# Mamba on one core: four PSUM copies per unit go from ScalarE to VectorE, and two uses of a PSUM bank swap strides

**Trace summary.** The page is one execution under the profiler, slowest core; times in us unless marked ns, Lnnn a source line. Parts: engine busy times, 40 slices in busy tenths (PEclk is TensorE's granted clock), DMA queues, the critical chain, the costliest instruction groups (busy, mean ns, idle before and its releaser), DMA issues. The chain is left out here.

```text
span 2994.1 us, 47171 instructions
## 1 busy us (share of the span) xinstructions
PE 2388.4 (80%) x15384; PEld 1375.9 (46%) x15385; DVE 1794.9 (60%) x2682; ACT 1287.4 (43%) x2469; POOL 893.3 (30%) x821
## 2 busy tenths in 40 slices
PE   4688878541999607999999999999999997599960
PEld 2566666430555304444444444444444444465540
DVE  2677677771899645666666666666666663443333
ACT  2888888410222111555555555455555544122210
POOL 1688788626333362000000000000000000350016
PEclk8799888755999856999999999999999999699985
DMA  5232322321111113222222222222232221221113
GB/s 185 69 98 93 94 86 94 127 82 45 33 35 35 39 44 113 83 68 88 83 83 78 67 88 83 83 80 73 81 89 78 78 60 47 73 85 43 42 51 94
DMA packets 255037, 228.32 MB, mean 76 GB/s; under 512 B 24401, under 2 KB 222610, under 8 KB 254610
## 3 DMA queue, kind: packets, MB, share of 16 engines
q1 hardware_dynamic: 213282, 193.67, 21.3%
q10 hardware_dynamic: 33392, 15.61, 1.8%
q0 software_dynamic: 8192, 16.79, 1.8%
HBM read 136.93 MB, written 89.08 MB: 75 GB/s over the span
## 5 line engine op out<-in xcount | busy, mean ns | idle before, releaser
L1897 ACT ACTIVATE at_prob<-at_T 128x512 f32<-128x512 f32 x1024 | 555.9, 595 | 639.4 <-PE at_T L1810 432.9
L1965 DVE TENSOR_REDUCE at_part<-at_S 128x2 f32<-128x1024 f32 x512 | 625.4, 1224 | 156.3 <-PE at_S L1785 145.1
L1798 PE MATMUL at_T<-at_Qm,at_KL 32*128 32x512 f32 (+3 forms) x1536 | 403.5, 506 | 2.0 <-ACT at_prob L1897 2.0
L1785 PE MATMUL at_S<-at_KL,at_Q 32*128 32x512 f32 (+3 forms) x1536 | 348.0, 536 | 36.3 <-DVE at_part L1965 35.8
L1798 PE MATMUL at_T<-at_Qm,at_KR 32*128 32x512 f32 (+3 forms) x1280 | 345.6, 509 | 0.0
L1727 POOL COPY at_qe<-at_qe 128x508 f32<-128x508 f32 x128 | 77.7, 607 | 864.9 <-ACT at_qe L1923 864.9
L1963 DVE TENSOR_TENSOR at_S<-at_S,a_slab 128x400 f32<-128x400 f32 (+4 forms) x320 | 154.2, 482 | 292.5 <-PE at_S L1785 276.7
L372 POOL TENSOR_TENSOR all_XN<-mb_h,mb_Crep 128x1024 f32<-128x1024 f32 x128 | 301.2, 2367 | 81.7 <-DVE mb_h L569 79.2
L1883 PE MATMUL at_AC<-at_prob,a_Vg 128*32 128x512 f32 x2048 | 272.5, 604 | 0.0
L1785 PE MATMUL at_S<-at_KR,at_Q 32*128 32x512 f32 (+3 forms) x1280 | 264.6, 494 | 5.9 <-DVE at_part L1965 5.9
L1785 PEld LDWEIGHTS at_S<-at_KL,at_Q 32*128 32x128 f32 x1536 | 125.3, 186 | 242.2 <-issue 126.7
(11 more groups left out here) (257 smaller groups left out, 4116.4 us busy)
## 6 DMA issues: line engine op xcount, KB each, us to landing
skew<-at_qe SPq DMA_DIRECT2D x128, 400.0 KB, 4.0
a_slab<-skew SPq DMA_DIRECT2D x128, 400.0 KB, 3.5
mb_Crep<-mamba_bc SPq DMA_DIRECT2D x128, 256.0 KB, 3.2
e_xs<-ffn_rows ACTq DMA_DIRECT2D x174, 64.0 KB, 1.7
ffn_outs<-e_o SPq DMA_DIRECT2D x174, 64.0 KB, 1.6
mb_Brep<-mamba_bc SPq DMA_DIRECT2D x40, 256.0 KB, 3.6
ffn_rows<-all_zero SPq DMA_DIRECT2D x18, 512.0 KB, 5.3
f_w<-in_L_ffn_W_dram SPq DMA_DIRECT2D x2, 2048.0 KB, 11.2
```

What stands on the lines that cost most here:

```text
L1785: last = pe.matmul(out[:, a - lo:b - lo], Q[strip(h), y % 2, L * P:(L + 1) * P], K[strip(h), y % 2, a:b], start=True, stop=True, skip_grou ...
L1798: last = pe.matmul(out[:, a:b], K[strip(h), y % 2, kt * P:(kt + 1) * P], Qm[strip(h), x % 2, a:b], start=first, stop=True, skip_group_chec ...
L1897: nc.scalar.activation(prob[:, g % NPROB, :], T[:, m % 3, :], ACT.Exp).then_inc(s["t_done"], 1)
L1965: dve.tensor_reduce(part[:, q % 2, half, h:h + 2], S[:, n % 2, :, :], AX, ALU.max, negate=True).then_inc(s["s_done"], 1)
```

**Starting point.**

- time, median of 3 runs (lowest to highest): 2993.22 us (2987.33 to 2997.67)
- profiled execution, its own time / its span: 2995.9 us / 2994.1 us
- busy over the whole span: PE, VectorE, ScalarE, GpSimd: 80%, 60%, 43%, 30%
- busy in 350 to 400 us: PE, VectorE, ScalarE, GpSimd: 40.16, 35.91, 43.58, 40.33 us of 50
- busy in 450 to 500 us: PE, VectorE, ScalarE, GpSimd: 42.35, 34.66, 44.46, 42.25 us of 50

**Reference program.**

```python
xz = x @ W_in
x_e, z = jnp.split(xz, 2, axis=-1)
xc = silu(conv(x_e) + conv_b)                       # 4 taps, per channel
x_dbl = xc @ W_x                                    # 64 for delta, 16 for B, 16 for C
delta = softplus(x_dbl[..., :64] @ W_dt + b_dt)
deltaA = exp(delta[..., None] * A)
deltaB_x = delta[..., None] * Bmat[:, :, None, :] * xc[..., None]
H = scan along the tokens: H[l] = deltaA[l] * H[l-1] + deltaB_x[l]
y = jnp.einsum('bldn,bln->bld', H, Cmat) + xc * D
y = y * silu(z)
out = x + y @ W_out
```

**Patch.** VectorE instead of ScalarE copies z0, z1, y0 and y1 out of PSUM, each after the scan of the stride in `USES`. The gated output is turned in stride 11 and copied in 12; the inputs are turned in 13 and copied in 14. The waits follow.

```diff
-    USES = (("conv0", 0, "act", 2), ("z0", 1, "act", 2), ("conv1", 3, "act", 5), ("z1", 4, "act", 5),
+    USES = (("conv0", 0, "act", 2), ("z0", 1, "dve", 2), ("conv1", 3, "act", 5), ("z1", 4, "dve", 5),
             ("dbl", 6, "act", 7), ("bt", 6, "act", 7), ("dt0", 8, "dve", 10), ("dt1", 8, "dve", 10),
-            ("ut0", 11, "dve", 12), ("ut1", 11, "dve", 12), ("y0", 13, "act", 14), ("y1", 13, "act", 14),
+            ("y0", 11, "dve", 12), ("y1", 11, "dve", 12), ("ut0", 13, "dve", 14), ("ut1", 13, "dve", 14),
             ("out", 15, "dve", 16))
...
-                    elif kind in ("z0", "z1"):
-                        if v:
-                            act.wait_ge(s["silu_ok"], v)
-                        nc.scalar.copy(pre[:, C + int(kind[-1]), :], bank(kind, v)).then_inc(s["act_free"], 1)
...
-                    else:
-                        c = int(kind[-1])
-                        if v:
-                            act.wait_ge(s["g_ok"], plan.use["out", v - 1] + 1)
-                        nc.scalar.copy(ygT[:, c, :], bank(kind, v)).then_inc(s["act_free"], 1)
 
                 def silu(v):
+                    act.wait_ge(*emptied("conv1", v))
                     act.wait_ge(*emptied("z1", v))
...
+                def take(kind, v):
+
+                    c = int(kind[-1])
+                    dve.wait_ge(s["g_ok"], plan.use[kind, v] + 1)
+                    if kind in ("z0", "z1"):
+                        if v:
+                            dve.wait_ge(s["silu_ok"], v)
+                        out = pre[:, C + c, :]
+                    else:
+                        if v:
+                            dve.wait_ge(s["g_ok"], plan.use["out", v - 1] + 1)
+                        out = ygT[:, c, :]
+                    dve.tensor_copy(out, bank(kind, v)).then_inc(s["dve_free"], 1)
...
-                    v = plan.unit("turned_inputs", t - 12)
+                    for kind, v in plan.emptied_at(t, "dve"):
+                        if kind in ("z0", "z1", "y0", "y1"):
+                            take(kind, v)
+                    v = plan.unit("turned_inputs", t - 14)
```

More of the change, by code:

```diff
@@ L429, in take @@
                         nc.scalar.copy(rows[:, v % 2, :], bank(kind, v)[0:R + 2 * NS, :]).then_inc(s["act_free"], 1)
-                    elif kind == "bt":
+                    else:
                         nc.scalar.copy(BT[:, v % 2, :, :], bank(kind, v)[:, 0:TILES * NS].rearrange(
                             "p (a n) -> p a n", n=NS)).then_inc(s["act_free"], 1)
-                    else:
-                        c = int(kind[-1])
-                        if v:
-                            act.wait_ge(s["g_ok"], plan.use["out", v - 1] + 1)
-                        nc.scalar.copy(ygT[:, c, :], bank(kind, v)).then_inc(s["act_free"], 1)
                 def silu(v):
+                    act.wait_ge(*emptied("conv1", v))
                     act.wait_ge(*emptied("z1", v))
```

**Effect.** The edit cost 2.1% of the run time.

| | before | changed |
|---|---|---|
| median of 4 runs (lowest to highest) | 2995.44 us (2987.33 to 2997.9) | 3058.84 us (3055.96 to 3059.85) |
| span of the profiled execution | 2994.1 us | 3054.2 us |
| start of silu for units 1 and 7 | 108.14, 471.54 us | 110.12, 528.12 us |
| from silu of unit 6 to silu of unit 7 | 60.94 us | 71.42 us |

The ratio is 1.0209, 95% interval 1.0197 to 1.0221: slower by 63.4 us. The forecast was 3029 us with a range up to 3046. The span grew by 60.1 us, and 56.6 us of it (528.12 - 471.54) had gathered before the last silu.

The account below looks back on a forecast made before the run. ScalarE was taken as busiest, but the order behind scans as decisive: silu's delay made 5 to 6 us a unit, less 0 to 1 of relief, times 7, about +36 us, giving 3029 us, range 3004 to 3046.

Parts of the forecast that it names:

- Late silu: ScalarE, units 1 to 7: silu waits for z1, copied after scan 5, and moves 5.7 us; nearly all of this stays.
- 36 us forecast: Whole run: 5 to 6 us a unit, some net relief elsewhere of 0 to 1, times 7 units: about +36 us.
- some net relief elsewhere of 0 to 1: Rest of each unit, outside the silu wait: 0 to 1 us net gain, set against 5 to 6 us a unit.
- Turned inputs behind scan 14: ScalarE, stride 15: inputs copied after scan 14 come 4.6 us later, some 2 to 3 after the gain; later waits swallow most.
- a gain ahead of it: Scans 12 to 14 start about 2 us sooner, less 1.3 us of copies, as PE no longer stops for u.
- ScalarE's 18.9 us less work: ScalarE, 8 units: four copies of about 0.59 us per unit come off, 18.9 us in all.
- the way to 2974 us: Rival: ScalarE is the limit, slack takes up waits, the copies' 18.9 us come off; faster by over 0.3% had chance 0.12.
- VectorE's additional work: VectorE takes over four copies per unit at 0.64 us each; which scan a copy stands behind matters more than its length.

**Why the prediction was wrong in size and right in direction.**

**Main cause.** VectorE copies z1 behind the scan of its stride, and that scan waits for other work. So silu on ScalarE starts late, and TensorE, whose next matmuls read silu's output, stops for about 4.5 us in the middle of a dense stretch. With the two z copies moved ahead of the scans of their strides, still on VectorE, and nothing else altered, the time went from 3058.84 to 2998.32 us, against 2998.02 us for the kernel before, measured beside it. The loss has two parts. With the changed kernel's TensorE fed throwaway matmuls during its wait, silu stayed as late but the time was 3020.6 us: 38 us came back with TensorE's clock, and the other 23 us (3020.6 - 2998.0) are what silu's lateness costs when that clock is up.

The split is not exact. With the z copies ahead of the scans, TensorE still fell to half clock later in the unit, among the matmuls ahead of softplus (granted clock 0.66 in 424 to 430 us); in the fed kernel it did not (1.00 in 440 to 444.3 us). So part of the 38 us can be more than the change had taken. Feeding TensorE in the kernel before was not run.

**Late silu: right, somewhat too large.** The prediction let silu wait until 415.0 for a copy that it had had at 409.3, and put the delay at 5.7 us a unit for 7 units. The trace of the changed kernel shows waits of 5.7 to 6.5 us ahead of silu, 44.4 us over units 1 to 7. But of the 36 us forecast only some 23 remained with the clock up. "From there to softplus ScalarE had almost no idle time, so nearly all of this stays" was too strict. ScalarE no longer spends 9.4 us on the z copies themselves, and a later silu also meets later inputs: its idle time ahead of softplus in units 1 to 7, 11.8 us before, was 3.5 us once TensorE's clock was held up. Two errors partly cancelled, by luck: this term was some 13 us too large, and the one left out, below, was 38 us.

ScalarE's ledger, from one profiled execution of each kernel, comes near this. Take the kernel with z on ScalarE and the rest changed (span 3001.3 us) as the start, and add up ScalarE's own lines, unit 0 included:

| | z on ScalarE | changed | changed, TensorE fed for the length of the wait |
|---|---|---|---|
| idle ahead of silu | 0.5 us | 45.3 us | 45.8 us |
| idle ahead of softplus | 23.4 us | 40.5 us | 9.7 us |
| the z copies | 9.2 us | 0 | 0 |
| sum | 33.1 us | 85.8 us | 55.5 us |
| more than the first | | 52.7 us | 22.4 us |
| the same with ScalarE's other waits in the Mamba part | | 55.1 us | 15.0 us |
| longer span than the first | | 52.9 us | 18.2 us |

The sums agree with the spans to about 3 us. The execution that they start from was the slowest of its kernel, whose median time is 2996.18 us; by medians the two differences are 62.7 and 24.4 us.

**The step that failed: the sum left out TensorE.** The prediction gave the wait ahead of silu to ScalarE and VectorE, and set "some net relief elsewhere of 0 to 1" against it. It did not follow silu's other reader. TensorE's line of `dbl` needs silu, it stands in order ahead of `bt`, the sums and `dt`, and softplus needs `dt`. Before, TensorE reached it without a gap and four matmul instructions took 1.88 us. Changed, it idled 4.50 us and they took 3.70 us, at a granted clock of 0.50 (1.2 GHz). From there to the end of the next transposes, what had taken 6.2 us took 12.1 us at or near half clock. Over the run, the matmuls of `dbl` rose from 16.9 to 28.7 us and ScalarE's idle time ahead of softplus from 19.6 to 40.5 us. Not every unit paid alike: in units 1 and 2 only the matmuls of `dbl` were slow (3.43 and 3.53 us) and softplus waited 2.2 us, in units 3 to 7 it waited 5.8 to 5.9 us.

The Trainium skill, page "TensorE: Matmul & The Clock Gate", section "HAM oscillation — how this bites in real kernels", describes a wait that recurs in every tile and lets the engine start each next tile throttled. The trace agrees: behind each of the eight waits for silu, the four matmul instructions of `dbl` took 3.29 to 3.70 us, against 1.88 us in units 1 to 7 before, without a wait. From silu to silu, units 4 to 7 took 71.4 to 71.6 us instead of about 61, and 64.8 to 65.0 us with the wait filled.

**Turned inputs behind scan 14: right.** The prediction had ScalarE begin its weighing of the turned u 4.6 us later, some 2 to 3 us after a gain ahead of it, and later waits swallow most of that. With that part of the change alone, ScalarE began it 25.8 us after softplus in the strides around 390 us, against 23.2 us before: 2.6 us later. ScalarE's waits ahead of the convolution copies, which come next, fell from 30.3 to 20.1 us over the run. Alone, that part of the change took 2996.18 us against 2998.02 us, a ratio of 0.9995 (0.9986 to 1.0005). TensorE's stops ahead of turning u and the gated output went from 58.3 + 11.1 us in all to 25.1 + 26.1 us, some 18 us less. That this pays for the later inputs is not shown apart; the time shows that the two sides balance.

**ScalarE's 18.9 us less work: never arrived.** That was the way to 2974 us. ScalarE's busy time fell from 1287.4 to 1268.2 us, as counted. Even with silu on time again the kernel took 2998.32 us, the same as before, because waits took the place of the copies: ScalarE waited 47.2 us for the turned inputs, where it had waited 7.7 us for them, 27.1 us for the turned output and copied that for 9.3 us; ahead of silu it waited 6.8 us, where it had copied z for 9.4 us. ScalarE had the highest busy share of the Mamba part, but the time is made by who waits for whom in a stride.

**VectorE's additional work: no cost of its own.** Copies of 21 us in all were added (10.9 for z, 10.1 for y), and the kernel that keeps them all but copies z ahead of the scan runs at 1.0005 (0.9995 to 1.0015) of the kernel before. The Trainium skill, page "PSUM — Partial Sum Buffer", section "Engine vs sequencer instructions", calls the queues of ScalarE, VectorE and GpSimd strict first in, first out. The trace agrees: placed ahead of the scan, the z1 copy ran at 411.54 us, in time in which VectorE would have waited; placed behind it, VectorE stood idle for 2.73 us ahead of the scan of 452.30 us, and the copy began at 454.67 us, when the scan was done.

**What to carry to other kernels.**

When an operation moves to another engine, price the instruction it is put behind, not its own 0.65 us; here the other side of the scan, for two copies a unit, was worth 60 us. Then follow every reader of the delayed result, and where TensorE is among them, look at whether it stood in a dense stretch: its time after the gap may double. If such a wait cannot be avoided, matmuls with results that are thrown away, as long as the wait and no longer, showed here what the clock costs: 4.48 us of them gave back 38 us over the run, 7.07 us only 16.

**What the runs showed of the hardware.**

How long TensorE stays at half clock does not follow from the length of its idle time. In the kernel before it stood still for 7.06 us ahead of turning u and was back near full speed soon after; in the changed kernel 4.50 us were followed by more than 10 us at 0.50, though it was busy all that time. The stretch of the kernel before, in the same columns as the changed kernel's stretches (the granted clock, 0.57, is the third number from the end):

```profile
378.20:382.00 3.80, 3.74 (x20) 3.77 (x21) 2.21 (x3) 2.44 (x6) 3.70 (x2) 0.57 0.41 136
```

The transposes at its end, eight in 1.04 us, have the pace of full clock:

```profile
381.60 1.04 PE L686 MATMUL mb_SL<-all_ident,mb_ub 128*128 128x128 f32 x8
```

The same idle time ahead of the same matmuls ended both ways within one execution of the changed kernel. In unit 2 TensorE idled 4.50 us, the granted clock was 0.51 for 3.3 us, and from 180.8 us on it was 1.00: the 16 instructions of `bt` took 1.85 us. In unit 6 it idled 4.50 us and they took 3.43 us. That shows in silu's starts too: they came 65.3 and 66.5 us after that of the unit before in units 2 and 3, and 71.4 to 71.6 us in units 4 to 7.

Nor does half clock need an idle stretch just before it. With the z copies ahead of the scans, TensorE was busy without a break from 410 to 430 us, at 1.00 until 424 us and at 0.66 after: two matmuls of 512 columns took 2.04 us at 425.9 us, and 1.12 us at 423.8 us. In the changed kernel the clock fell likewise at 474 us (0.53), inside uninterrupted work. What decides between these cases no run here isolated, and it stays open.
